# A branch hint at the head of each engine's loop in a two-block attention kernel

## The chip, the cores and the metric

The kernel runs on one core of a Trainium2 chip. The metric is the device time of one execution in microseconds (us). Five engines work side by side: TensorE (PE, with its weight loads as PEld), VectorE (DVE), ScalarE (ACT), GpSimd (POOL) and SyncE (SP), which issues the transfers. Each has its own instruction stream, and the streams meet only through semaphores.

## The reference

Two blocks in a row on 64 sequences of 128 tokens with 256 features. The first has three transformer layers of 8 heads (a softmax, a decay worked out from the cumulated softmax, a second softmax), two of them with a feed-forward part of 1024; the second is cross-attention with 16 heads and a layer norm.

```python
y = transformer_layer(1, ctx, ctx, ctx, True, P(0))
x = transformer_layer(1, x, x, x, False, P(1))
x = transformer_layer(0, x, x, y, True, P(2))
# cross-attention of x on ctx:
scores = q @ k.T / sqrt(16) * m - (1 - m) * 1e10
out = layer_norm(softmax(scores) @ v @ wo + bo + x)
```

## The kernel before

The 64 sequences are worked in 32 groups of two. Each engine has a table (`TENSOR`, `SCALAR`, `VECTOR`, `POOL`, `SYNC`) that writes out the order of its steps in one turn. A step stands there with a number from 0 to 2 that says by how many turns its group lags, so one turn works on three groups at once. `run_turns` (L257 to L263) lays the turns out on each engine: turns 0 to 2 are written out one after the other (`BEFORE`), turns 3 to 31 are one loop body that is passed 29 times (`LOOP`), and turns 32 and 33 are again written out (`AFTER`). The loop's closing branch is therefore taken 28 times and falls through once. The five engines have loops of their own and no barrier at the branch; each takes it when it comes to it. In the profile the loop's register, branch and loop-head instructions have line L260.

In ScalarE's table the last step of a turn is `("turn", 0, 1)`, the copy of a transposed tile to `f_buf` (L459), and the first is `("exp1", (3, 0, 0))`, eight exponentials of cross-attention scores with their sums (L802). Behind it comes `("vx",)`, the copy of the cross-attention's values to `xv_t` (L476), then copies to `h_buf` and `probs_f`. On TensorE the step `("pt", (3, 0, 0), 0)` (transposes of probabilities `X`, L673) needs the exponentials of that first step and the bank of `gen_ps` that the copy to `xv_t` frees. Behind it stands `("k", 2)`, a projection of `h_buf` with `k_w` (L623). The results of that go by VectorE (`k_f`, L465) and by SyncE's transfers (`k_diag`, L556) back to TensorE's next scores (L652).

Of the kernel before, what the change touches and what calls it, by code (L numbers as in the profile page):

```python
# [252 lines left out]
LOOP = (LATEST + 1, GROUPS)  # L253
# [3 lines left out]
def run_turns(eng, turn_of):  # L257
    for it in BEFORE:
        turn_of(Now(it))
    with eng.Fori(*LOOP) as it:  # L260
        turn_of(Now(it))
    for it in AFTER:
        turn_of(Now(it))  # L263

def build(nc, t):
# [4 lines left out]
    with ExitStack() as ctx:  # L271
# [223 lines left out]
        def _(sp):  # L495
# [95 lines left out]
            def turn_of(now):  # L591
                for g, d, step in now.steps(SYNC):
# [4 lines left out]
                    else:  # L597
                        store(now, g, d)

            run_turns(sp, turn_of)  # L600
            sp.wait_ge(out_done, 16 * GROUPS + SEED)

        @block.tensor
        def _(pe):
# [155 lines left out]
            def turn_of(now):  # L760
                for g, d, step in now.steps(TENSOR):
# [20 lines left out]
                    last.then_inc(gen_full[i], 1)  # L782

            run_turns(pe, turn_of)

        @block.scalar
        def _(act):
# [56 lines left out]
            def turn_of(now):  # L844
                for g, d, step in now.steps(SCALAR):
                    if step[0] in GENERAL_KINDS:
                        read(act, False, now, g, d, step)
                    else:
                        {"exp1": exp1, "ln": logarithm, "root": root, "effect": effect, "exp2": exp2, "spread": spread}[step[0]](now, d, step[1])

            run_turns(act, turn_of)

        @block.vector
# [269 lines left out]
```

## Time and profile before

| | |
|---|---|
| median of 3 runs | 3373.2 us (3372.44 to 3375.31) |
| profiled execution | 3372.7 us, span 3371.0 us |
| mean granted TensorE clock | 0.970 |
| PE busy | 2990.0 us (89% of the span) |
| DVE busy | 2802.8 us (83%) |
| ACT busy | 2715.9 us (81%) |
| POOL busy | 775.8 us (23%) |
| DMA | 101.66 MB |

The span is the time from the first to the last instruction of the program; the execution's own time is 1.7 us longer. An engine counts as busy while it computes, not while its sequencer waits, branches or issues.

### The profile page before, as it was taken

Reading aid. Unit: us, or ns where it says so; the run is one execution under the profiler, and the core shown is the slowest. Engines: PE = TensorE matmul, PEld = TensorE weight load, DVE = VectorE, ACT = ScalarE, POOL = GpSimd, SP = SyncE. Lnnn points to the kernel's source line nnn. Section 1 sums busy time; section 2 is a strip of 40 time slices with the busy share of each in tenths; the row PEclk is TensorE's granted clock in tenths of the full one; section 3 lists DMA queues with packets and bytes.
Section 4 is the critical chain, followed back from the end, with each engine's and each line's share of the span. In section 5 each row is a group of like instructions: output and inputs, shape, how many; then the busy total and the mean of one; then the engine's idle time right before and its main releaser. Section 6 shows DMA issues by size and latency. Waiting matters only on the chain.

```text
span 3371.0 us, 71476 instructions
## 1 busy us (share of the span) xinstructions
PE 2990.0 (89%) x19520; PEld 2204.6 (65%) x19520; DVE 2802.8 (83%) x5825; ACT 2715.9 (81%) x10244; POOL 775.8 (23%) x1111
## 2 busy tenths in 40 slices
PE   2689999999999999999999999999999998999986
PEld 1466676666676666676666666666666666666664
DVE  3688988888988888988888988888988888988883
ACT  1688888888888888888888888888888887888883
POOL 1212222222222222222222221222221222221221
PEclk9799999999999999999999999999999999999998
DMA  5000101000101000101100001000101101001100
GB/s 160 20 25 25 32 25 33 27 26 25 30 25 33 27 26 25 30 25 33 28 26 25 29 24 33 29 26 25 28 24 33 29 28 29 24 24 33 29 17 10
DMA packets 166407, 101.66 MB, mean 30 GB/s; under 512 B 36697, under 2 KB 165709, under 8 KB 166221
## 3 DMA queue, kind: packets, MB, share of 16 engines
q1 hardware_dynamic: 166220, 99.97, 10.4%
q14 instruction: 167, 1.36, 0.1%
q8 instruction: 20, 0.33, 0.0%
HBM read 56.26 MB, written 10.01 MB: 20 GB/s over the span
## 4 chain that ended last, share of the span: by engine, by line
PE 55%; DVE 19%; issue 12%; SPq 4%; ACT 3%; DMA 2%; POOL 1%; DVEq 0%; ACTq 0%; POOLq 0%
PE gen_ps L623 17%; PE gen_ps L755 13%; PE gen_ps L709 6%; PE gen_ps L673 4%; SPq L556 4%; PE gen_ps L690 3%; DVE E L920 3%; PE scores_ps L664 2%; ACT X L802 2%; PE scores_ps L652 2%; DVE X L929 2%; PE gen_ps L718 2%; PE gen_ps L631 2%; PE gen_ps L684 2%; DVE res L964 2%
## 5 line engine op out<-in xcount | busy, mean ns | idle before, releaser
L802 ACT ACTIVATE X<-X,nm 128x128 f32<-128x128 f32 x1536 | 596.0, 405 | 56.7 <-DVE nm L945 55.8
L802 ACT ACTIVATE E<-scores_ps,nm 128x128 f32<-128x128 f32 x1536 | 542.3, 406 | 24.2 <-DVE nm L912 24.0
L912 DVE TENSOR_REDUCE nm<-scores_ps 128x8 f32<-128x1024 f32 x320 | 390.3, 1220 | 182.0 <-PE scores_ps L652 113.6
L623 PE MATMUL gen_ps<-f_buf,up_w 128*128 128x256 f32 x2048 | 466.1, 383 | 0.8 <-ACT f_buf L459 0.8
L1052 POOL TENSOR_SCALAR_AFFINE_SELECT X<-X 128x1024 f32<-128x1024 f32 x192 | 211.2, 1100 | 1100.8 <-DVE X L939 1100.0
L755 PE MATMUL gen_ps<-down_w,hidden 128*128 128x256 f32 x2048 | 459.7, 379 | 0.0
L802 ACT ACTIVATE X<-scores_ps,nm 128x128 f32<-128x128 f32 x1024 | 362.3, 400 | 116.6 <-issue 60.9
L673 PE MATMUL gen_ps<-ident,X 128*128 128x128 f32 x2560 | 380.0, 283 | 79.2 <-ACT xv_t L476 39.8
L929 DVE SCALAR_TENSOR_TENSOR X<-E,rz,decay 128x128 f32<-128x128 f32 x1536 | 431.0, 350 | 3.7 <-DVE E L920 0.5
L920 DVE TENSOR_TENSOR_SCAN E<-chain,E 128x1024 f32<-128x1024 bf16 x192 | 429.8, 2238 | 0.0
L623 PEld LDWEIGHTS gen_ps<-f_buf,up_w 128*128 128x128 f32 x2048 | 382.7, 191 | 70.5 <-issue 21.9
L673 PEld LDWEIGHTS gen_ps<-ident,X 128*128 128x128 f32 x2560 | 293.5, 143 | 201.9 <-issue 104.8
L755 PEld LDWEIGHTS gen_ps<-down_w,hidden 128*128 128x128 f32 x2048 | 381.7, 190 | 55.5
L450 ACT COPY probs_f<-gen_ps 128x512 f32<-128x512 f32 x448 | 257.2, 610 | 150.6 <-PE gen_ps L673 148.0
L802 ACT ACTIVATION_READ_ACCUMULATOR E<-scores_ps,nm 128x1 f32 x1536 | 377.7, 246 | 0.0
L1066 POOL TENSOR_SCALAR rz_wide<-rz 128x128 f32<-128x128 f32 x256 | 191.3, 763 | 573.3 <-DVE rz L951 573.3
L802 ACT ACTIVATION_READ_ACCUMULATOR X<-X,nm 128x1 f32 x1536 | 312.3, 203 | 0.0
L945 DVE TENSOR_REDUCE nm<-X 128x8 f32<-128x1024 f32 x192 | 232.3, 1210 | 59.5 <-POOL X L1052 59.5
L802 ACT ACTIVATION_READ_ACCUMULATOR X<-scores_ps,nm 128x1 f32 x1024 | 246.0, 240 | 0.0
L709 PE MATMUL gen_ps<-o_w,att_f 128*128 128x256 f32 x768 | 238.0, 444 | 5.6 <-DVE att_f L455 5.5
L821 ACT ACTIVATE X<-X,root_floor 128x1024 f32<-128x1024 f32 x192 | 232.1, 1209 | 13.0 <-DVE X L929 13.0
L652 PE MATMUL scores_ps<-k_diag,k_f 64*128 64x256 f32 x1536 | 221.8, 408 | 14.6 <-DMA k_diag<-k_f 12.7
(124 smaller groups left out, 5491.7 us busy)
## 6 DMA issues: line engine op xcount, KB each, us to landing
k_diag<-k_f SPq DMA_DIRECT2D x768, 32.0 KB, 1.9
xk_diag<-xk_f SPq DMA_DIRECT2D x1024, 8.0 KB, 1.8
ctx_f<-in_ctxT SPq DMA_DIRECT2D x32, 256.0 KB, 3.2
ctx_t<-in_ctx SPq DMA_DIRECT2D x32, 256.0 KB, 2.8
x_f<-in_xT SPq DMA_DIRECT2D x32, 256.0 KB, 2.6
x_t<-in_x SPq DMA_DIRECT2D x32, 256.0 KB, 2.6
cx_f<-in_ctxT SPq DMA_DIRECT2D x32, 256.0 KB, 2.7
out<-out_t SPq DMA_DIRECT2D x32, 256.0 KB, 2.2
```

Of the source, the lines that this page charges most:

```text
L450: last = copy(probs_f[:, P_SLOT[u], half * BANK:(half + 1) * BANK], ps[:, :])
L623: mm = nc.tensor.matmul(ps[:, i * T:(i + 1) * T], w[:, k, c * P:(c + 1) * P], src[:, k, :], start=(k == 0), stop=(k == C - 1))
L652: mm = nc.tensor.matmul(out[:, bank * BANK + c * 2 * S:bank * BANK + (c + 1) * 2 * S], k_f[l % 2][rows, c, b * S:(b + 1) * S], k_diag[rows ...
L673: mm = nc.tensor.transpose(ps[:, j * S:(j + 1) * S], X[:, X_SLOT[u], i * S:(i + 1) * S], ident[:, :])
L709: nc.tensor.matmul(out, att[:, b, c, :], w[:, c, :], start=(c == 0), stop=False)
L755: nc.tensor.matmul(out, hidden[:, f, b * S:(b + 1) * S], down_w[l][:, f, :], start=(f == 0), stop=False)
L802: a = nc.scalar.activation(dst[:, cols], src[:, cols], ACT.Exp, bias=minus_max[:, h:h + 1], accum_out=sums[:, h:h + 1])
L821: nc.scalar.activation(x, x, ACT.Ln, bias=root_floor[:, :]).then_inc(ln_done, 1)
L912: nc.vector.tensor_reduce(nm1[:, UNIT[u], :], unit_heads(scores_ps[SLOT[u]][:, :]), AX_X, ALU.max, negate=True).then_inc(max1_done, 1)
L920: nc.vector.tensor_tensor_scan(e, chain[FIRST_KEY_MASK[u[0]]][:, ::-1], e, 0.0, ALU.mult, ALU.add).then_inc(scan_done, 1)
L929: ins = nc.vector.scalar_tensor_tensor(out=X[:, p, i * S:(i + 1) * S], in0=E[:, E_SLOT[u], i * S + 1:(i + 1) * S + 1], scalar=rz1[:, UNIT[ ...
L945: nc.vector.tensor_reduce(nm2[:, UNIT[u], :], unit_heads(X[:, X_SLOT[u], :]), AX_X, ALU.max, negate=True).then_inc(max2_done, 1)
```

## The change

`run_turns` opens the loop with another call of the same loop construct, on the same one engine, with `hint_back_edge=True`.

```diff
-    with eng.Fori(*LOOP) as it:
+    with eng.bass.Fori(*LOOP, engines=(eng.engine,), hint_back_edge=True) as it:
         turn_of(Now(it))
```

It puts one instruction, BRANCH_PREFETCH_HINT, at the head of each engine's loop body. [...] It is executed once a turn. All other instructions, their order and their waits stay as they were.

On ScalarE, where the loop body begins (behind the copy to `f_buf` that ends turn 2), the difference is this; `ISA` at L260 is the loop's register arithmetic and L424 belongs to the wait ahead of the first exponentials.

```order
 L459 COPY f_buf<-gen_ps 128x512
 L260 UNCONDITIONAL_BRANCH
+L260 BRANCH_PREFETCH_HINT
 L260 ISA
 L424 ISA
```

Nothing else differs on ScalarE; the hint is what the branch at the end of the body now jumps to. On TensorE, at its loop's head, behind the feed-forward matmuls of turn 2, it is the same.

```order
 L623 MATMUL gen_ps<-f_buf,up_w 128x256 x4
 L260 UNCONDITIONAL_BRANCH
+L260 BRANCH_PREFETCH_HINT
 L260 ISA
 L408 ISA
```

VectorE, GpSimd and SyncE have one such row each as well.

## Rows read from the trace of the kernel before

**Rows 1.** The page's first part: busy us, share of the span, count.

```profile
PE 2990.0 (89%) x19520; PEld 2204.6 (65%) x19520; DVE 2802.8 (83%) x5825; ACT 2715.9 (81%) x10244; POOL 775.8 (23%) x1111
```

**Rows 2.** Waits, whole trace: engine, tile, line, releaser: us, times, longest.

```profile
PE gen_ps L673 <- ACT xv_t L476: 39.8, 28, 1.9
ACT X L802 <- issue: 60.9, 28, 2.6
```

**Rows 3.** Chain of work that ended last, 1031 to 1042: start us, us, what.

```profile
1031.58 0.04 ACT f_buf L459
...
1031.65 0.04 ACTq L260
1031.69 2.58 issue
...
1037.37 0.54 ACT xv_t L476 x2
...
1037.96 0.66 PE gen_ps L673 x4
```

**Rows 4.** Instructions of L260, 1000 to 1130: count, ns min/median/max, first and last start.

```profile
L260 ACTq COMPARE_BRANCH  x1: 45/45/45, 1031.6 to 1031.6; - x1
L260 ACTq FUSED_REGOPS  x1: 59/59/59, 1034.3 to 1034.3; - x1
...
L260 PEldq COMPARE_BRANCH  x1: 220/220/220, 1048.6 to 1048.6; - x1
L260 PEldq FUSED_REGOPS  x1: 59/59/59, 1048.9 to 1048.9; - x1
...
L260 DVEq COMPARE_BRANCH  x1: 56/56/56, 1059.3 to 1059.3; - x1
L260 DVEq FUSED_REGOPS  x1: 74/74/74, 1059.6 to 1059.6; - x1
```

**Rows 5.** DMA queues: instruction packets, 1032 to 1132, then 1031.7 to 1034.4.

```profile
q14 instruction: 5, 0.04, 0.1%
...
q14 instruction: 1, 0.01, 1.3%
```

**Rows 6.** DMA queues, 1050 to 1070: the only queue listed.

```profile
q1 hardware_dynamic: 980, 0.57, 10.1%
```

**Rows 7.** Windows, one turn: us, PE, PEld, DVE, ACT, POOL busy, clock, DMA, GB/s.

```profile
1032.00:1132.00 100.00, 91.62 (x609) 68.06 (x610) 86.44 (x179) 84.22 (x320) 23.97 (x34) 0.98 0.10 28
```

**Rows 8.** Timeline of PE, 1024 to 1048: start, us, instruction, idle before.

```profile
1031.38 0.59 PE L659 MATMUL scores_ps<-pad_bias,ones 128*128 128x512 bf16 x2
...
1037.96 0.66 PE L673 MATMUL gen_ps<-ident,X 128*128 128x128 f32 x4 [1.56 <-ACT xv_t L476]
1038.45 1.99 PE L623 MATMUL gen_ps<-h_buf,k_w 128*128 128x256 f32 x8
```

**Rows 9.** Timeline of PE behind the last turn of the loop, 3250 to 3262.

```profile
3251.66 0.59 PE L659 MATMUL scores_ps<-pad_bias,ones 128*128 128x512 bf16 x2
...
3256.09 1.04 PE L673 MATMUL gen_ps<-ident,X 128*128 128x128 f32 x8
3256.96 1.96 PE L623 MATMUL gen_ps<-h_buf,k_w 128*128 128x256 f32 x8
```

**Rows 10.** Timeline of ACT at the same two places.

```profile
1031.58 0.58 ACT L459 COPY f_buf<-gen_ps 128x512 f32<-128x512 f32 x1 [0.97 <-PE gen_ps L718]
1034.47 0.37 ACT L802 ACTIVATE X<-scores_ps,nm 128x128 f32<-128x128 f32 x1 [2.31 <-issue]
...
3251.86 0.58 ACT L459 COPY f_buf<-gen_ps 128x512 f32<-128x512 f32 x1 [0.98 <-PE gen_ps L718]
3252.34 0.37 ACT L802 ACTIVATE X<-scores_ps,nm 128x128 f32<-128x128 f32 x1
```

**Rows 11.** Timeline of DVE, then SP, about 1025 to 1047.

```profile
1038.65 0.69 DVE L450 COPY probs_f<-gen_ps 128x512 f32<-128x512 f32 x1 [1.52 <-PE gen_ps L673]
...
1040.48 0.88 DVE L465 TENSOR_SCALAR k_f<-gen_ps,k_bias 128x256 f32<-128x256 f32 x2 [1.14 <-PE gen_ps L623]
...
1025.02 10.17 SPq L561 DMA_DIRECT2D xk_diag<-xk_f  x16
1041.60 5.36 SPq L556 DMA_DIRECT2D k_diag<-k_f  x8
```

**Rows 12.** Waits, whole trace: TensorE's longest on VectorE.

```profile
PE gen_ps L718 <- DVE x_tok L991: 115.0, 34, 4.3
```

## The prediction

> **What bounds the kernel now.** I read the page first. TensorE is busy for 89% of the span, VectorE for 83% and ScalarE for 81% [rows 1]. No engine is full, and none has room enough to be left out, so a turn is set by a ring of waits between them. One turn of 100 us shows the same: PE 91.6, DVE 86.4, ACT 84.2 us [rows 7]. TensorE, the fullest, has about 8 us of idle time in it. The question for this change is whether any of that comes from a branch.
>
> The view of waits answers it. ScalarE stands idle ahead of the exponentials at L802 with "issue" as the releaser, that is, with nothing to wait for that the profile shows, for 60.9 us in 28 times [rows 2]. 28 is the number of times that the loop's closing branch is taken. The chain of work that ended last shows one of them: the copy to f_buf, the branch at L260, then 2.58 us of "issue", then the exponentials, the copy to xv_t, and only then TensorE's transposes [rows 3]. In the chain of the whole trace such a piece stands behind each of the 28 branches.
>
> The other engines don't pay it. From the branch to the loop's next instruction ScalarE takes 1034.3 - 1031.6 = 2.7 us, TensorE 1048.9 - 1048.6 = 0.3 us and VectorE 1059.6 - 1059.3 = 0.3 us [rows 4]. The view of DMA queues shows why: in one turn five packets of the kind "instruction" are moved, 0.04 MB in all, so some 8 KB each, and one of them falls between ScalarE's branch and its next instruction [rows 5]. From 1050 to 1070, in which VectorE branches, there is none [rows 6]. ScalarE's body is the largest after TensorE's (320 engine instructions a turn against VectorE's 179 and GpSimd's 34 [rows 7]). I read this as: ScalarE doesn't have the code at its loop's head any longer when it jumps there, and fetches it then; the others still have theirs.
>
> [...]
>
> **The change part by part.** One hint a turn on each engine.
>
> *ScalarE's stall.* If the hint works, the code is there at the branch, and the branch costs what it costs on TensorE and VectorE, 0.3 us. The stall shrinks by 2.7 - 0.3 = 2.4 us; against it stands the hint itself. No row shows one. From below it is nothing, from above the dearest sequencer instruction at these heads, TensorE's branch of 220 ns; I take 60 ns, the nearest in kind being the register instruction of 59 to 74 ns [rows 4]. ScalarE is then 2.3 us earlier.
>
> *What that is worth to TensorE.* TensorE waits 1.56 us for the copy to xv_t in the turn shown [rows 8], and 39.8 / 28 = 1.42 us on average [rows 2]. Ahead of this wait it was busy, so it can't gain more than the wait and what hangs on it. The trace has the case without the stall: behind the loop's last turn the branch falls through, ScalarE goes from the copy to f_buf to the exponentials in 3252.34 - 3251.86 = 0.48 us in place of 1034.47 - 1031.58 = 2.89 us [rows 10], and TensorE has no idle time at L673 [rows 9]. From the scores' first matmul (L659) to the projection with k_w, TensorE takes 3256.96 - 3251.66 = 5.30 us there, and 1038.45 - 1031.38 = 7.07 us in the turn with the stall [rows 8, 9]. That is 1.77 us, 0.21 more than the wait, since the transposes then run in one piece. For the average turn I take 1.42 + 0.21 = 1.63 us.
>
> *Does it stay won?* It does if nothing else binds less than 1.6 us behind. VectorE is idle for 1.52 us until the same transposes release it, and for another 1.14 us until the projection does [rows 11], so it has 2.7 us. SyncE has issued its transfers by 1025.02 + 10.17 = 1035.2 and waits till 1041.6 for k_f [rows 11]. ScalarE itself is 2.3 us earlier and needs 1.6. So at this point of the turn every engine that binds the rest of it can move by 1.6 us, and the whole turn behind it moves. A later wait, such as TensorE's for x_tok, 115.0 / 34 = 3.4 us [rows 12], is between two points that move alike, and stays.
>
> *The hint on the other engines.* TensorE, VectorE, GpSimd and SyncE pay the hint too and gain nothing. Their next work is queued or waits for others (SyncE above all, [rows 11]); uncovered, 28 x 0.06 = 1.7 us on the one engine that binds there. I take 0.5 us.
>
> [...]
>
> The sum against the profiled execution: 3372.7 - 28 x 1.63 + 0.5 + 2 = 3372.7 - 45.6 + 2.5 = 3329.6 us. The median of the runs shown is 0.5 us above that execution, which gives 3330 us. This is 1.3% less. A measurement of this kernel can tell about 0.2%, or 6.7 us, from no change.
>
> **The rivals.**
>
> *A. All of the wait is won, as above: 0.70.* With the least wait that I would expect (1.3 us a turn, no further gain) and the dearest loop end it is 3373 - 36 + 7 = 3344; with 1.77 us a turn and nothing paid it is 3373 - 50 = 3323.
>
> *B. Part is given back later in the turn: 0.13.* TensorE comes earlier to a place where VectorE doesn't, and the wait for x_tok grows [rows 12]. VectorE's 86 busy us in 100 [rows 7] speak for it, its 2.7 us of idle time at the place against it. With 0.5 to 1.0 us a turn kept it gives 3373 - 28 + 2 = 3347 to 3373 - 14 + 2 = 3361.
>
> *C. The hint does nothing: 0.10.* The code is still fetched at the branch, and each turn has the hint on top: 3373 + 28 x 0.06 = 3375, no change. [...]
>
> *D. Slower: 0.04.* The hint makes an engine that now holds its whole loop fetch at the branch as well, because the announced code pushes out code still in use. On TensorE each such stall would be 2.4 us in each of 28 turns, 67 us; with ScalarE's gain it is 3330 + 67 = 3397. It decides from 1.63 us a turn on TensorE upward. Against it: TensorE and VectorE hold their loops now with room for the branch to cost 0.3 us [rows 4].
>
> *E. More is won: 0.03.* If ScalarE's 2.3 us all came through, because its later work binds too, it would be 3373 - 64 = 3309.
>
> **The numbers.** The predicted time is A's, 3330 us. Leaving out C, D and E (0.17) the range has to hold A and most of B: 3322 to 3356 us. A's own range is 3323 to 3344. Faster by over 0.2%: A, B and E, 0.86. Within 0.2%: C, 0.10, less what its cost might add, 0.09. Slower: D and that rest, 0.05.
>
> **What the changed profile would show.** Right: "ACT X L802 <- issue" gone or under 0.3 us each; from ScalarE's branch to its next instruction 0.3 us; "PE gen_ps L673 <- ACT xv_t" gone; the turn 1.6 us shorter; no instruction packet between ScalarE's branch and its next instruction. Each step can fail by itself: if the stall stays, it is C; if the stall is gone and the turn is shorter by much less than 1.6 us, it is B, and the view of waits names the wait that grew; if TensorE's or VectorE's branch takes over 2 us, it is D. The forecast would be wrong above all if the hint must come closer to its branch than a whole turn ahead, or if the wait for xv_t has a second releaser that stands just behind.

## The result, and the profile after

The changed kernel takes 3319.28 us (median of 4, 3318.26 to 3319.66) against 3374.26 us (3372.44 to 3376.56) before: ratio 0.9836, 95% interval 0.9819 to 0.9853. It is faster by 55 us; 44 us were forecast, and 3319.28 lies below the range. The profiled execution took 3318.26 us, with a span of 3316.5 us.

The page of the changed kernel, first part: busy us, share of the span, count. The numbers of instructions are those of [rows 1]; TensorE's same matmuls take 17 us less.

```profile
PE 2972.9 (90%) x19520; PEld 2198.4 (66%) x19520; DVE 2801.7 (84%) x5825; ACT 2721.5 (82%) x10244; POOL 776.7 (23%) x1111
```

The instructions of L260 of the changed kernel, 1000 to 1100. The hints are there, 31 to 46 ns each, and ScalarE goes from its branch to the next instruction in 0.2 us, where it took 2.7 us [rows 4].

```profile
L260 SPq BRANCH_PREFETCH_HINT  x1: 46/46/46, 1008.3 to 1008.3; - x1
...
L260 ACTq COMPARE_BRANCH  x1: 49/49/49, 1019.7 to 1019.7; - x1
L260 ACTq BRANCH_PREFETCH_HINT  x1: 31/31/31, 1019.9 to 1019.9; - x1
...
L260 PEldq BRANCH_PREFETCH_HINT  x1: 31/31/31, 1035.1 to 1035.1; - x1
...
L260 DVEq BRANCH_PREFETCH_HINT  x1: 39/39/39, 1045.8 to 1045.8; - x1
```

TensorE's timeline of the changed kernel, 1019 to 1027, the place of [rows 8]. No idle time stands at L673, the transposes run as one piece of eight, and from L659 to the projection with k_w it is 1024.72 - 1019.42 = 5.30 us, to the hundredth what [rows 9] had shown for the turn without a stall.

```profile
1019.42 0.59 PE L659 MATMUL scores_ps<-pad_bias,ones 128*128 128x512 bf16 x2
...
1023.85 1.04 PE L673 MATMUL gen_ps<-ident,X 128*128 128x128 f32 x8
1024.72 1.96 PE L623 MATMUL gen_ps<-h_buf,k_w 128*128 128x256 f32 x8
```

The waits of the changed kernel, whole trace. Both rows of [rows 2] are gone; the wait of [rows 12] is what it was.

```profile
PE gen_ps L718 <- DVE x_tok L991: 115.3, 34, 4.3
```

The DMA queues from 500 to 3150: first the instruction packets of the kernel before, then the only queue that the changed one has. I read an instruction packet as a fetch of code: in the kernel before there were five a turn of some 8 KB each, one of them between ScalarE's branch and its next instruction [rows 5]. In 26 turns there is not one left.

```profile
q14 instruction: 131, 1.07, 0.1%
```

```profile
q1 hardware_dynamic: 126978, 74.12, 9.8%
```

So every sign that the forecast named is there. What it had not named is the rest of the turn. ScalarE's branches are now 98.99 us apart on average (98.95 to 99.03), and were 100.95 us (100.21 to 102.38): 1.96 us a turn, where TensorE's stretch from L659 to L623 became shorter by 1.64 us (6.94 to 5.30, mean of 28). Before the loop and behind it nothing changed: 425.4 and 425.8 us to the first branch, 119.0 and 119.1 us behind the last. Single executions scatter by more there (425 to 431 us over the eleven profiled kernels that enter the loop at this place, 117 to 124 us over all thirteen). The missing 0.32 us a turn, 9 us in all, lie inside the loop. None of TensorE's other waits shrank there by more than 0.3 us in all (for x_tok 92.1 and 92.4 us in 27 turns), so they lie in its busy time.

The granted clock shows a place for them. It stood in the rows of the kernel before as well, 0.98 over the turn of [rows 7], and the forecast made nothing of it. First the instructions of L260 of the kernel before, in two stretches (the last two numbers are the first and last start), then TensorE's wait for x_tok in each of them, then windows (us, busy times, PEclk, DMA share, GB/s).

```profile
L260 ACTq COMPARE_BRANCH  x2: 45/45/45, 929.7 to 1031.6; - x2
```

```profile
L260 ACTq COMPARE_BRANCH  x2: 45/45/45, 1031.6 to 1132.2; - x2
```

```profile
1014.85 1.11 PE L718 MATMUL gen_ps<-ident,x_tok 128*128 128x128 f32 x4 [3.42 <-DVE x_tok L991]
1116.89 1.11 PE L718 MATMUL gen_ps<-ident,x_tok 128*128 128x128 f32 x4 [3.39 <-DVE x_tok L991]
```

```profile
1014.00:1017.20 3.20, 2.35 (x8) 2.07 (x9) 3.20 (x6) 1.85 (x11) 1.53 (x3) 0.51 0.00 0
1017.60:1020.60 3.00, 3.00 (x12) 2.46 (x11) 1.15 (x4) 2.21 (x12) 1.03 (x2) 0.50 0.27 93
1116.50:1119.50 3.00, 2.61 (x8) 2.07 (x9) 3.00 (x6) 1.65 (x10) 1.08 (x3) 0.50 0.00 0
1120.00:1123.00 3.00, 3.00 (x18) 2.57 (x17) 2.00 (x9) 2.32 (x11) 1.03 (x2) 1.00 0.32 105
```

Once a turn TensorE idles 3.4 us for x_tok. About the end of that wait its granted clock falls to half (PEclk 0.50), and it works at that for a while before PEclk is 1.00 again. In the first of these turns the clock is down for 6.8 us and the turn takes 101.9 us; in the second it is down for 3.4 us and the turn takes 100.6 us. In the whole loop of the kernel before there are 19 turns of the short kind, 100.60 us on average (100.21 to 101.08), and 9 of the long kind, 101.67 us (one of the nine has two falls of 3.4 us, and at 102.38 us is the longest). In the changed kernel all 28 are of the short kind, at the same place of the turn. Added up, the clock is down for 126.3 us in the loop before and for 95.6 us in the loop after.

```profile
1103.17 1.12 PE L718 MATMUL gen_ps<-ident,x_tok 128*128 128x128 f32 x4 [3.42 <-DVE x_tok L991]
```

```profile
1103.20:1106.20 3.00, 3.00 (x10) 2.46 (x11) 3.00 (x6) 1.65 (x10) 0.69 (x1) 0.50 0.00 0
1106.80:1109.80 3.00, 3.00 (x20) 2.60 (x19) 2.18 (x8) 1.99 (x10) 0.84 (x2) 1.00 0.36 120
```

Short against short it is 100.60 - 98.99 = 1.61 us a turn, close to the stretch's 1.64; and 9 x (101.67 - 100.60) = 9.6 us would be the ones that the forecast lacked. The two parts add up to the loop's difference by the way they are made, so this alone proves nothing. Whether the clock is the cause was tried on the chip.

### The profile page after: what moved, and what is told of

Read it like the earlier page. It is cut to its first block, busy times and chain, and to the rows that moved or that the text cites. A ratio compares the mean times of both kernels' runs of the same rounds, so it can differ in the third digit from the quotient of the medians.

```text
span 3316.5 us, 71621 instructions
## 1 busy us (share of the span) xinstructions
PE 2972.9 (90%) x19520; PEld 2198.4 (66%) x19520; DVE 2801.7 (84%) x5825; ACT 2721.5 (82%) x10244; POOL 776.7 (23%) x1111
## 4 chain that ended last, share of the span: by engine, by line
PE 58%; DVE 20%; issue 9%; SPq 4%; DMA 2%; ACT 2%; POOL 1%; DVEq 0%; POOLq 0%
PE gen_ps L623 17%; PE gen_ps L755 12%; PE gen_ps L709 6%; PE gen_ps L673 4%; SPq L556 4%; PE gen_ps L631 4%; PE scores_ps L664 3%; DVE E L920 3%; PE gen_ps L690 3%; PE gen_ps L718 3%; DVE X L929 2%; PE scores_ps L652 2%; PE gen_ps L684 2%; DVE res L964 2%; DMA k_diag<-k_f 2%
## 5 line engine op out<-in xcount | busy, mean ns | idle before, releaser
L623 PE MATMUL gen_ps<-f_buf,up_w 128*128 128x256 f32 x2048 | 464.5, 382 | 0.8 <-ACT f_buf L459 0.8
L623 PEld LDWEIGHTS gen_ps<-f_buf,up_w 128*128 128x128 f32 x2048 | 381.6, 190 | 70.0 <-issue 21.8
L673 PE MATMUL gen_ps<-ident,X 128*128 128x128 f32 x2560 | 368.1, 279 | 38.3 <-DVE v_t L469 21.6
L673 PEld LDWEIGHTS gen_ps<-ident,X 128*128 128x128 f32 x2560 | 288.2, 142 | 152.6 <-issue 100.8
L945 DVE TENSOR_REDUCE nm<-X 128x8 f32<-128x1024 f32 x192 | 232.3, 1210 | 59.6 <-POOL X L1052 59.6
L939 DVE SCALAR_TENSOR_TENSOR X<-X,scores_ps 128x1024 f32<-128x1024 f32 x192 | 232.5, 1211 | 0.0
```

What stands on the lines that cost most here:

```text
L623: mm = nc.tensor.matmul(ps[:, i * T:(i + 1) * T], w[:, k, c * P:(c + 1) * P], src[:, k, :], start=(k == 0), stop=(k == C - 1))
L673: mm = nc.tensor.transpose(ps[:, j * S:(j + 1) * S], X[:, X_SLOT[u], i * S:(i + 1) * S], ident[:, :])
L939: nc.vector.scalar_tensor_tensor(out=x, in0=x, scalar=1e-5, in1=scores_ps[p][:, :], op0=ALU.max, op1=ALU.mult).then_inc(scores_free[p], 1)
```

## The experiments

Theory 1: the gain is ScalarE's fetch at its branch, as forecast, and what is beyond it is the clock's. Theory 2: what is beyond it comes from the hints on the other engines.

**The hint on ScalarE alone, and on all but ScalarE.**

```diff
-    with eng.Fori(*LOOP) as it:
+    with eng.bass.Fori(*LOOP, engines=(eng.engine,), hint_back_edge=eng.engine == mybir.EngineType.Activation) as it:
```

> Hint on ScalarE's loop alone. Theory 1 (the whole gain comes from ScalarE's fetch at its branch; what is beyond TensorE's wait is given back by TensorE's clock): as the changed kernel, 3319 us within 3 us, turns of 98.98 us. Theory 2 (the hints on the other engines bring the 9.7 us beyond the wait, by cheaper branches): 3329 us. No fetch of instructions inside the loop in either.

Measured: 3319.22 us (4 runs), ratio to before 0.9839 [0.9822, 0.9855], turns of 98.99 us. That is the changed kernel to 0.1 us.

The other kernel has `!=` in place of `==`.

> Hint on every engine but ScalarE. Theory 1: as the kernel before, 3374 us within 4 us, ScalarE still idle for 2.2 us behind each of 28 branches, five instruction packets a turn. Theory 2: 9.7 us less, 3364 us. A loss of more than 7 us would mean that a hint harms an engine whose loop is held anyway.

Measured: 3379.32 us (10 runs) against 3373.99, ratio 1.0015 [1.0005, 1.0024]. Its waits:

```profile
ACT X L802 <- issue: 59.6, 28, 2.5
PE gen_ps L673 <- ACT xv_t L476: 38.6, 28, 1.7
```

Theory 2 falls. Four of the five hints bring nothing; if anything they cost 5 us, 0.15%, a little more than the 4 us that the expectation allowed. The profiled execution has 2 us of it ahead of the loop, 2 us inside and 2.5 us behind it.

**The loop's place in the code, without a hint.**

```diff
+    with eng.bass.Fori(*LOOP, engines=(eng.engine,), head_slot={eng.engine: 0} if eng.engine == mybir.EngineType.Activation else None) as it:
```

Expected: no stall and no fetch in the loop, 3319 us as with the hint. Rival (a branch that jumps back over 320 or more instructions always fetches): 3374 us.

Measured: 3322.77 us, ratio 0.9851 [0.9835, 0.9868]. From 500 to 3150 its DMA queues have no fetch but one of 16 KB, which I take for TensorE's (ahead of the loop of the kernel before, TensorE executes some 260 instructions between two such packets, ScalarE, VectorE and SyncE under 100 each):

```profile
q8 instruction: 1, 0.02, 0.0%
```

The 3.5 us above the changed kernel come from the start: this placement passes the loop once more, the first branch still fetches (2.4 us, a turn of 101.70 us), and the next turns come down from 99.31 to 98.99 us over some ten turns.

> As the one with slot 0, but the body begins at slot 8 and reaches by 7 instructions into a fourth block. The theory of four kept blocks expects the stall back in full, 2.2 us behind each branch and 3374 us, from a shift of 8 instructions. Rival (alignment of the head itself matters, not the number of blocks): 3319 us.

Measured: 3372.89 us (10 runs), ratio 0.9995 [0.9984, 1.0006], with the fetches back in its DMA queues from 500 to 3150, and the stall in its waits (29 times, since this placement enters the loop by a branch too):

```profile
q14 instruction: 130, 1.06, 0.1%
```

```profile
ACT X L802 <- issue: 61.6, 29, 2.4
PE gen_ps L673 <- ACT xv_t L476: 39.5, 29, 1.6
```

Eight instructions of shift are worth 50 us. The theory on record before these two runs, four blocks held and one of them fetched ahead, expected both. What the runs show is the stall with a body that touches four blocks and none with one that touches three; how many blocks are held was not shown.

The hint is itself an instruction, and the body with it has 384, which is 3 x 128 to the instruction. So the changed kernel might have gained by its place alone. The runs below with more waits on ScalarE rule that out: their bodies have 402, 412 and 419 instructions, fit into three blocks nowhere, carry the hint, and have no instruction packet at all from 500 to 3150. How the hint does it no run shows. What they show is that of the five fetches a turn of the kernel before none is left in a loop with the hint on ScalarE, and that with the hint on the other four engines alone ScalarE still stands idle for 59.6 / 28 = 2.1 us behind each branch.

**The stall without the fetch.** `wait_apart` on a semaphore that is long full costs ScalarE 0.081 us each and holds it as the fetch did.

```diff
             def turn_of(now):
+                for _ in range(0 if now.static else 34):
+                    wait_apart(act, act_step, 3)
                 for g, d, step in now.steps(SCALAR):
```

> The changed kernel with 34 waits on a semaphore that is long full put at the head of ScalarE's turn in the loop, about 0.065 us each, 2.2 us together: the stall without the fetch. Theory 1: as before the change, TensorE waits for xv_t again by 1.3 us or more, and the time is back near 3370 us, clock loss with it. Rival (the fetch harms by itself, by its traffic or by emptying the queue): clearly below 3360 us.

Measured: 3419.63 us, ratio 1.0129 [1.011, 1.0148]. The waits were longer than I had put them (0.081, not 0.065 us), so ScalarE stood for 2.77 us a turn and TensorE waited 2.0 us. The clock is down for 6.8 us in every one of 28 turns, of 102.40 us each; windows of this kernel:

```profile
1127.30:1130.30 3.00, 2.22 (x8) 1.94 (x9) 3.00 (x5) 1.65 (x10) 1.47 (x3) 0.50 0.00 0
1130.70:1133.70 3.00, 3.00 (x12) 2.44 (x11) 1.15 (x5) 2.34 (x13) 1.03 (x2) 0.50 0.26 88
```

> As the one with 34, with 17 waits, about 1.1 us a turn. ScalarE has about 0.35 us of room behind its branch in the changed kernel, so TensorE should wait 0.75 us a turn at the transposes: 3319 + 21 = 3340 us if only the wait counts. If the clock gives and takes with the length of the turn, it is off that line by up to 10 us.

Measured: 3361.24 us, ratio 0.9958 [0.9944, 0.9973]. TensorE waits for xv_t about as expected (17.6 us in 28 times, 0.63 us each for 0.75), but the time is 21 us above the forecast, where 10 were allowed for the clock: 12 of 28 turns have the long fall.

> The changed kernel with 27 waits of 0.081 us (seen in the runs with 17 and 34) at the head of ScalarE's turn, 2.2 us: the length of the stall before, without a fetch. Theory 1: TensorE waits 1.4 us for xv_t, turns of 101 us on average and 3374 us within 6 us. Rival (the fetch costs something beside its length): below 3365 us.

Measured: 3371.40 us (10 runs), ratio 0.9993 [0.9983, 1.0003]. Its waits:

```profile
ACT X L802 <- issue: 63.2, 29, 2.2
PE gen_ps L673 <- ACT xv_t L476: 40.9, 29, 1.4
```

A stall of the same length without a fetch costs what the fetch costs, 52 us against the changed kernel, and TensorE's stretch from L659 to L623 is 6.95 us in both, so I see no price of the fetch beside its length. That the whole times agree to within 3 us is in part luck. All its 28 turns have the short fall and take 100.69 us, 1.70 above the changed kernel, so its loop is 7 us shorter than that of the kernel before; the profiled execution is 5 us longer ahead of the loop and 2.5 us behind it. Nor is the short fall one fixed price: these turns take 100.44 and 100.95 us alternately, and the fall begins 0.4 us before the end of the wait for x_tok in the one and 1.5 us behind it in the other.

**TensorE kept busy through the wait for x_tok.** In the step `("turn", 2, 2)` matmuls whose result nobody reads are put ahead of the wait; they write the bank that the step's transposes then fill, so the output is the same.

```diff
+                if (l, which) == (2, 2) and not now.static:
+                    for _ in range(14):
+                        nc.tensor.matmul(ps[:, 0:T], up_w[2][:, 0, 0:P], up_w[2][:, 0, 0:T], start=True, stop=True)
                 pe.wait_ge(tok_done, tok_order.upto(now, d, ("tok", l, which)))
```

> The kernel before with 14 matmuls of 256 columns put ahead of TensorE's wait for x_tok in each loop turn (they write the bank that the step behind them fills, and nobody reads them). They cover about 3.0 us of the 3.4 us that TensorE idles there. Clock theory: the fall to half clock behind this wait comes from that idle time; without it each turn loses no clock and is 1.5 us shorter or more, 3374 - 45 = 3329 us. Rival (the fall has another cause, or the matmuls delay the step behind them): 3374 us or above.

Measured: 3393.5 us, ratio 1.005 [1.0031, 1.0069]. Each of these float32 matmuls stands in the trace as two, so that 14 took 6.2 us in place of 3.0, and the next step came 2.7 us late. PEclk stayed at 1.00 through the whole loop, but the time forecast (3329 us) was missed by over 64 us.

> The changed kernel with the same 14 matmuls. Clock theory: without falls of the clock the difference to the kernel before with the fillers is the 1.63 us a turn of TensorE's wait alone, 46 us, not 55 us; the time is about 3283 us. Rival (the 9.7 us beyond the wait have nothing to do with the clock): the difference stays 55 us.

Measured: 3350.57 us (3344.88 to 3351.16), ratio 0.9924 [0.9906, 0.9942]; late in the same way, clock held too. The medians of the pair are 43 us apart, below both numbers that were on record for it (46 and 55). With no fall in either kernel, the turns are 101.58 us (without the first of the loop, which took 103.27) and 99.92 us, 1.66 apart.

> The kernel before with 7 filler matmuls ahead of TensorE's wait for x_tok in place of 14. Each was seen to be two matmul instructions of 0.216 us, so 7 take 3.0 us and stay inside the 3.4 us that TensorE idles there. If the clock no longer falls: the turn of 101.57 us seen with 14 loses the 2.6 us by which these delayed the next step, about 98.9 us, and the time is 3374 - 57 = 3317 us. If 0.4 us of idle time is enough for the clock to fall: 3374 us.

Measured: 3324.47 us, ratio 0.9855 [0.9838, 0.9873], turns of 99.35 us where 98.9 were expected. The clock no longer falls in the loop.

> The changed kernel with 7 fillers. Clock theory: 99.92 - 2.6 = 97.3 us a turn, 28 x 1.65 = 46 us less than the kernel before with 7 fillers, about 3271 us: the hint alone is worth 46 us, and what the pair of kernels without fillers shows beyond it is the clock's. Rival (a difference of 55 us with the clock held too): 3262 us.

Measured: 3282.65 us (3280.23 to 3284.7), ratio 0.9731 [0.9714, 0.9748], turns of 97.66 us. TensorE's timeline at the filled wait, and a window of one turn:

```profile
1090.79 3.29 PE L717 MATMUL gen_ps<-up_w 128*128 128x256 f32 x14
1094.29 0.66 PE L721 MATMUL gen_ps<-ident,x_tok 128*128 128x128 f32 x4 [0.21 <-DVE x_tok L994]
```

```profile
1000.00:1100.00 100.00, 96.38 (x640) 71.85 (x640) 89.20 (x188) 87.19 (x331) 25.01 (x36) 1.00 0.11 30
```

The fillers leave 0.21 us of the wait, the clock never falls, and the turn is 1.33 us shorter than the changed kernel's. Hint or no hint, it is now 99.35 - 97.66 = 1.69 us a turn, 47 us in the loop. The time itself is 12 us above the clock theory's 3271, of which the longer turn is 10 (97.66 for 97.3). Outside the loop this pair differs by 6 us the other way (behind it 117.3 and 123.9 us), and the medians are 42 us apart. The stretches behind the loop, first without the hint, then with it:

```profile
3207.00:3324.40 117.40, 86.98 (x536) 61.80 (x534) 56.56 (x128) 55.88 (x225) 15.74 (x26) 0.92 0.04 12
```

```profile
3159.00:3282.90 123.90, 90.07 (x536) 64.00 (x534) 56.51 (x128) 56.04 (x225) 15.73 (x26) 0.88 0.04 12
```

The same work has TensorE busy for 3.1 us more at the lower mean clock, so about half of the difference may be the clock's; the rest I can't explain.

## Why the prediction was wrong, step by step

The length of one turn and what the trace shows in it, for all kernels (stretch: from L659 to the projection with k_w; falls: turns with the clock down for 3.4 and for 6.8 us; turn: mean over the loop, 28 turns, 29 with a chosen slot):

```
kernel                   stretch us   falls: short, long   turn us
before                      6.94          19,  9           100.95
changed                     5.30          28,  0            98.99
hint on ScalarE alone       5.30          28,  0            98.99
hint on all but ScalarE     6.90          18, 10           101.01
no hint, slot 0             5.36          28,  1            99.12
no hint, slot 8             6.90          19, 10           101.01
changed, 17 waits           6.15          16, 12           100.39
changed, 27 waits           6.95          28,  0           100.69
changed, 34 waits           7.52           0, 28           102.40
before, 14 fillers          6.92           0,  0           101.64
changed, 14 fillers         5.30           0,  0            99.92
before, 7 fillers           6.96           0,  0            99.35
changed, 7 fillers          5.31           0,  0            97.66
```

*ScalarE's stall is a fetch, and the hint removes it.* Right. 2.7 us became 0.2 us where 0.3 was forecast. The hint is 31 ns on ScalarE where 60 was taken.

*1.63 us a turn on TensorE.* Right as the price of the wait: 1.64 measured on that stretch, and 1.61, 1.66, 1.69 and 1.70 us for the turn in the four pairs in which both kernels have only short falls or none (before's short turns and changed; 14 fillers; 7 fillers; 27 waits and changed).

*It stays won.* Right: no later wait took its place (rival B fell), x_tok's wait is the same.

*The hints elsewhere and the loop's end, 0.5 + 2 us.* No run shows either term. The 2 us for the end of the loop, in the sum and in B's numbers and as 7 us in A's 3344, were the author's estimate. The changed kernel has 119.1 us behind the loop for 119.0 and 425.8 us ahead of it for 425.4, and the kernel with the hint on ScalarE alone is no faster. The forecast lost some 2 us here. The run with the other four hints alone, 5 us slower, is the most that speaks for one.

*The step that failed is the one that made a turn's gain of the wait alone: 28 x 1.63 = 45.6 us.* The loop became shorter by 54.9 us (2826.5 - 2771.6). The wait for x_tok was named, and rightly said to stay; the clock that TensorE is granted behind it was put at nothing, without a reason. It falls there in each turn, and how long it stays down is different from turn to turn. Short against long fall is 1.07 us before, and 1.2 us with 17 waits. With that, each loop's length against the changed kernel's is the stretch's difference times 28 plus the long falls: before 45.9 + 9 x 1.07 = 55.5 (measured 54.9), 17 waits 23.8 + 12 x 1.2 = 38.2 (39.4), 34 waits 62.2 + 28 x 1.2 = 95.8 (95.7), 27 waits 46.2 + 0 (47.7). That the falls themselves come from the idle time is shown by the fillers: without it there are none. The sum for before holds nearly by construction and the 1.2 was taken from 17 waits, so those for 34 and 27 waits are the ones that test the account. The strongest evidence is the two pairs with fillers: with the clock held in both kernels the hint is worth 1.66 and 1.69 us a turn, and not 1.96.

Which fall is long can be read from where it begins. In the loops of the nine kernels whose TensorE waits the full 3.4 us for x_tok there are 254 falls at that wait. The 69 that begin 0.71 to 1.79 us before the wait ends all last 6.8 us; the 185 that begin later, from 0.69 us before its end to 1.61 us behind it, all last 3.4 us. In the changed kernel the fall begins within 0.2 us of the wait's end in every turn; with slot 0 it comes there from 1.1 us behind over the ten turns in which the turn's length comes down to 98.99 us. With 34 waits it begins 1.0 us before the end in every turn; in the kernel before and with 17 waits the place changes from turn to turn. I read this as the length of a turn and the clock depending on each other. The sums above describe these traces and aren't a rule that gives the falls of another kernel.

What stays open is why a fall begins where it does, and so which kernel has many long ones. It isn't the length of the stall alone: before and with 27 waits it is the same, and they have 9 and 0. The kernel before scatters by 16 us (3367 to 3383 us over 19 runs), the changed one by 1.4 us over 4. That fits falls that come out differently in each run before, but only one run of each was profiled.

*The rivals.* C (the hint does nothing), D (it harms an engine that holds its loop) and E (more than TensorE's wait is won, because ScalarE's later work binds) didn't come. E's number, 3309, was nearer the truth than it deserved: its mechanism isn't what brought the 9 us. A's upper bound came from the one turn shown, 1.77 us, and so left no room for anything that isn't this wait; nor was that turn the dearest, for its wait was 1.56 us and the longest 1.9 us [rows 2].

## What to carry to other kernels

Look behind every loop's branch for idle time with no releaser, and for instruction packets there: here it was a fetch, 2.4 to 3.0 us from branch to next instruction, of an engine whose loop body touched four blocks of 128 instructions, and either a hint on that engine alone or another place of the loop's head took it away. What it is worth is what waits behind it, here 1.64 us of a stall of 2.2 us. And look at the granted clock behind a wait that stays the same length when a turn gets shorter: here the turns with 6.8 us at PEclk 0.50 behind it were 1.07 us longer than those with 3.4 us, and they went from 9 to none. Filling that wait with matmuls that nobody reads brought another 37 us here with 7 of them, which end before the wait does, and cost 31 us with 14, which don't.

## What the runs showed of the hardware

- The instruction packets of ScalarE's loop were of 8 KB, in the middle of the body 128 executed instructions apart (kernel before). A body of 383 instructions had no such packet from 500 to 3150 us when it began at slot 0 of a block, and stalled 2.1 us at each branch when it began at slot 8. With the hint bodies of 384, 402, 412 and 419 instructions had none either. Packets of 16 KB came some 260 executed instructions of TensorE apart.
- From a taken branch without a fetch to the loop's next instruction it was 0.2 to 0.4 us on every engine (0.21 to 0.38 over all kernels), with or without a hint; with the fetch it was 2.4 to 3.0 us on ScalarE. A hint in the loop took 31 to 46 ns of the sequencer in the median of each engine, 61 ns at most.
- About the end of 3.4 us of idle time TensorE's granted clock fell to 0.50 for 3.4 or 6.8 us; the fall was long whenever it began 0.71 us or more before the wait's end (69 of 254). With 3.29 us of matmuls in that time the granted clock was 1.00 in the whole turn, and the turn 1.3 us shorter.
